# Two routings and two attentions of a small transformer: loads ahead of copies in the queue, projections ahead of set-up and of the turn

## The diff under test

In the routing without results (`route0`), SyncE issues the loads of all 8 groups first and then the stores of transposed tokens. In `route1` a group's load comes at its step as before, and the store that followed it now belongs to a group two further back. In the first attention the first step (projection of sequence 0's queries and keys, its bias and its halves) stands ahead of the bias set-up and the memsets of `member2` and `member3`. The routing's `finish` and its exponential move behind step 0. The wait for the two memsets moves to the first load that needs them. In the second attention TensorE projects the values before the turn of the previous sequence's probabilities, not after it.

```diff
@@ norm_and_route, SyncE
-            for g in range(2):
-                load_group(g, g)
-            for t in range(2, groups + 2):
-                if live(t): load_group(t, t % 2)
-                keep_turned(t - 2, t % 2)
+            if results is None:
+                for g in range(groups):
+                    load_group(g, g % 2)
+            for t in range(groups + 4):
+                if live(t) and results is not None: load_group(t, t % 2)
+                if live(t - 4): keep_turned(t - 4, t % 2)
@@ causal_attention, TensorE
+            step(FIRST)
             pe.wait_ge(b_wide_set, 1)
             nc.tensor.matmul(bank_o[:, 0:D], o_cols[:, 0:P], w_out[:], start=True, stop=True).then_inc(b_turned, 1)
-            pe.wait_ge(v_ones_set, 2)
-            for t in range(FIRST, LAST):
+            for t in range(FIRST + 1, LAST):
+                if t == 3:
+                    pe.wait_ge(v_ones_set, 2)
                 step(t)
@@ causal_attention, SyncE
             def load_for_shifted(s):
 
+                if s == 0:
+                    sp.wait_ge(q_zeroed, 2)
                 wait(sp, t_ready, UNITS * (s - 1))
@@
             sp.wait_ge(k_ones_set, 2)
-            sp.wait_ge(q_zeroed, 2)
@@ causal_attention, ScalarE
-            routing.finish_exp(nc, act, False)
             for t in range(FIRST, LAST):
                 step(t)
+                if t == 0:
+                    routing.finish_exp(nc, act, False)
@@ causal_attention, VectorE
+            step(FIRST)
             nc.vector.tensor_copy(o_cols[:, 0:P], b_v[:].to_broadcast([P, P])).then_inc(b_wide_set, 1)
+            for member in members[2:4]:
+                nc.vector.memset(member[:].bitcast(F32), 0.0).then_inc(q_zeroed, 1)
             dve.wait_ge(b_turned, 1)
             nc.vector.tensor_tensor(b_out[:], bank_o[:, 0:D], b_out[:], ALU.add).then_inc(b_all_set, 1)
-            for member in members[2:4]:
-                nc.vector.memset(member[:].bitcast(F32), 0.0).then_inc(q_zeroed, 1)
-            routing.finish(nc, dve, const, False, TAGS[0], oT[:].rearrange("p g q -> p (g q)"))
-            dve.wait_ge(b_all_set, 1)
-            for t in range(FIRST, LAST):
+            for t in range(FIRST + 1, LAST):
                 step(t)
+                if t == 0:
+                    routing.finish(nc, dve, const, False, TAGS[0], oT[:].rearrange("p g q -> p (g q)"))
+                    dve.wait_ge(b_all_set, 1)
@@ attention, TensorE
             def both(s, p):
                 project(s, p)
+                project_v(s, p)
                 turn(s - 1, 1 - p)
-                project_v(s, p)
                 scores(s, p)
                 weigh(s - 1, 1 - p)
```

## The computation

```python
x = L0_attn_encodings                                   # 32 sequences x 256 tokens x 128
xn = _layernorm(x, axis=-1)
x = x + _L0_attn_ref(xn, ...) + _L0_ffn_ref(xn, ...)    # causal attention, 16 heads; top 2 of 8 experts
xn = _layernorm(x, axis=-1)
x = x + _L1_attn_ref(xn, ...) + _L1_ffn_ref(xn, ...)    # attention, 1 head; shared + top 2 of 7 experts
return x

# L0 attention: qkv = xn @ attn_W + attn_b; softmax(mask(k q / sqrt(8))); combined @ out_W + out_b
# L0 ffn: logits = xn @ Wg.T; top 2; softmax over the two; sum of w * (gelu(xn W1 + b1) W2 + b2)
# L1 attention: softmax(q * 128 ** -0.5 @ k.T) @ v, no mask, no output projection
# L1 ffn: swiglu(shared) + sum over the top 2 of w * swiglu(expert)
```

## Baseline

| | us |
|---|---|
| median of 3 runs | 1733.64 (1732.87 to 1735.14) |
| profiled execution, its own time | 1731.3 |
| its span | 1729.6 |
| TensorE matmul busy | 1452.7 (84%) |
| VectorE busy | 1156.5 (67%) |
| ScalarE busy | 790.3 (46%) |
| GpSimd busy | 790.8 (46%) |

### One profiled run, no edit

The page is one execution under the profiler, slowest core; times in us unless marked ns, Lnnn a source line. Parts: engine busy times, 40 slices in busy tenths (PEclk is TensorE's granted clock), DMA queues, the critical chain, the costliest instruction groups (busy, mean ns, idle before and its releaser), DMA issues. The chain is left out here.

```text
span 1729.6 us, 37479 instructions
## 1 busy us (share of the span) xinstructions
PE 1452.7 (84%) x11608; PEld 1222.6 (71%) x11608; DVE 1156.5 (67%) x3281; ACT 790.3 (46%) x1631; POOL 790.8 (46%) x914
## 2 busy tenths in 40 slices
PE   2629999999999967999991344897899999996999
PEld 2625555555555537999991244776899999996999
DVE  5657766666666625767665655454788888884777
ACT  3404566566656544666552231554444444441222
POOL 1043666666666663555550076772344444442110
PEclk9999999999999988999995556999899999998999
DMA  3327666667666517888863242221767776742232
GB/s 101 100 81 203 189 190 172 178 178 193 175 179 176 163 46 225 249 250 251 247 185 118 73 152 70 85 87 45 250 217 216 218 216 215 211 149 89 82 86 60
DMA packets 190139, 275.58 MB, mean 159 GB/s; under 512 B 22944, under 2 KB 150176, under 8 KB 190048
## 3 DMA queue, kind: packets, MB, share of 16 engines
q1 hardware_dynamic: 168864, 227.42, 45.5%
q0 software_dynamic: 21184, 47.03, 8.0%
HBM read 193.29 MB, written 71.63 MB: 153 GB/s over the span
## 5 line engine op out<-in xcount | busy, mean ns | idle before, releaser
L783 POOL DMA_INDIRECT rows_out<-experts_y,experts_target x282 | 289.5, 1026 | 355.1 <-DVE experts_y L737 200.5
L1193 DVE TENSOR_REDUCE att_maxima<-att_bank_s 128x2 f32<-128x512 f32 (+1 forms) x384 | 257.4, 686 | 134.7 <-PE att_bank_s L938 134.5
L813 POOL DMA_INDIRECT rows_in<-xn,routing_slot x256 | 251.4, 982 | 145.6 <-DVE xn L314 78.6
L604 PE MATMUL experts_y_ps<-experts_pack,experts_hT 128*128 128x128 f32 x2256 | 274.7, 275 | 0.2 <-ACT experts_hT L654 0.2
L604 PEld LDWEIGHTS experts_y_ps<-experts_pack,experts_hT 128*128 128x128 f32 x2256 | 264.3, 192 | 0.4 <-issue 0.4
L593 PE MATMUL experts_hid_ps<-experts_x_high,experts_w_high 128*128 128x256 f32 x844 | 251.2, 298 | 0.0
L593 PE MATMUL experts_hid_ps<-experts_x_low,experts_w_high 128*128 128x256 f32 x844 | 239.5, 284 | 0.0
L593 PE MATMUL experts_hid_ps<-experts_x_high,experts_w_low 128*128 128x256 f32 x844 | 239.0, 283 | 0.0
L1136 ACT ACTIVATE att_probs_a<-att_bank_t 128x512 f32<-128x512 f32 x256 | 152.7, 598 | 165.1 <-PE att_bank_t L967 164.8
L967 PE MATMUL att_bank_t<-member,att_k_dense 98*128 98x512 f32 x384 | 185.6, 486 | 1.2 <-ACT att_probs_a L1136 1.1
L934 PE MATMUL att_bank_s<-member,att_q_dense 96*128 96x512 f32 x384 | 171.2, 449 | 8.5 <-DMA member<-stacks 7.8
(11 more groups left out here) (193 smaller groups left out, 3000.7 us busy)
## 6 DMA issues: line engine op xcount, KB each, us to landing
experts_pack<-in_packs SPq DMA_DIRECT2D x70, 768.0 KB, 4.5
experts_pack<-in_packs SPq DMA_DIRECT2D x71, 578.0 KB, 4.5
member<-stacks SPq DMA_DIRECT2D x256, 96.0 KB
experts_tok<-rows_in SPq DMA_DIRECT2D x141, 132.0 KB, 2.8
stacks<-att_parts SPq DMA_DIRECT2D x64, 256.0 KB
att_q_dense<-stacks SPq DMA_DIRECT2D x32, 384.0 KB
att_k_dense<-stacks SPq DMA_DIRECT2D x32, 384.0 KB
xnT<-route_xnT_now SPq DMA_DIRECT2D x16, 512.0 KB, 3.1
```

Source lines behind the costliest of these rows:

```text
L604: last = nc.tensor.matmul(y_ps[j % 2][:, s, :], hT[j % 2][:, c, s * P:(s + 1) * P], wp(j)[:, o + c * D:o + (c + 1) * D], start=(c == 0), s ...
L783: nc.gpsimd.indirect_dma_start(rows_out, at, y[j % NY][:, s, :], None).then_inc(y_out[j % NY], 16)
L813: nc.gpsimd.indirect_dma_start(rows, at, row, None).then_inc(scattered, 16)
L1193: nc.vector.reduce_max(maxima[s % 2][:, t, members[0]:members[-1] + 1, g], bank_s[u % 3][:].rearrange("p (m k) -> p m k", m=len(members)), ...
```

## Forecast, written ahead of the run

Where the change acts, the prediction took transfers and hand-overs, not TensorE, to set the pace. Savings of 22 + 6 + 21 + 8 = 57 us gave 1677 us, range 1667 to 1688 us, with the expert stages unchanged.

## On the chip

New time over old: 0.9667, so faster.

The changed kernel takes 1676.69 us (1674.82 to 1676.83, 3 runs) against 1733.64 us: a ratio of 0.9667, with a 95% interval of 0.9645 to 0.9689. The forecast was 1677 us. It is less than the 56.95 us between the medians, because the profiled execution of the kernel before (1731.3 us) was 2.3 us under its median.

A forecast was written before the change was run, and what follows sets the result against it.

The forecast's parts named there:

- First routing, forecast 22 us: First routing: with all loads ahead of the stores, VectorE's waits for loads go, giving 22 us.
- the length of a group: First routing: about 10.6 us a group becomes about 4.7 us for groups 3 and 4, 6.5 to 7.7 us for later three.
- First attention, forecast 6 us: First attention's start: the stack reaches its loads some 13 us earlier, but the gain is about 6 us.
- The step that only VectorE's idle time can go: First attention: 8.5 us of memsets and 7 us of the routing's end stay on VectorE before a maximum.
- Second routing, forecast 21 us in place of VectorE's 30: Second routing: VectorE ends 30 us earlier, but GpSimd's scatters start only 21 us earlier, so the stage gives 21 us.
- the 48 scatters close the stage: Second routing's end: GpSimd's 48 scatters, 1.28 us each, follow each other from the first numbering; VectorE already waits 9.3 us.
- Second attention, forecast 8 us: Second attention: values ahead of the turn take about 0.26 us off a 4.12 us round, 31 rounds, 8 us.
- The remaining scatters still just fit.: Second attention: the remaining 96 GpSimd scatters, 123 us, still just fit in the shortened stage.
- The clock.: Expert stages: TensorE granted half the clock for some 80 us more, giving 1757 us; slower had chance 0.02.

## Review

### Why the prediction was right

The main cause: in both routings a load stood in SyncE's program behind a store that waited for ScalarE, and VectorE idled until the load landed. These waits were 23.9 us in the first routing and 32 us in the second behind its first group. Both are gone from the changed kernel's trace; with one routing's order alone changed the kernel took 1713.02 us (19.8 us less), with the other's alone 1710.84 us (22.0 us less), together 42 of the 57 us. The rest came from an earlier start of the first attention (6.6 us alone) and from the second attention's values projected ahead of the turn (10.0 us alone, 8 us of it in that stage's trace).

The Trainium skill, page "DMA: Bandwidth & Descriptors", section "Anatomy of one DMA — SWDGE (gpsimd) path", says that "DMA engines do not wait on semaphores" and that the issuing engine's sequencer does the waiting before it dispatches. The trace agrees: with no wait between them SyncE issued all 8 loads of the first routing in 12.50 us, and before, the load of group 3 went out at 24.51 us, after the store that had waited for ScalarE.

Point by point:

- **First routing, forecast 22 us.** Right in kind, a little too large: 20.5 us in the trace, 19.8 us timed with the loads alone. The step that missed is the length of a group. The forecast had 6.5 to 7.7 us for each of the last three; they took 8.88, 6.20 and 7.58 us (24.85 and 29.70 us are the starts of groups 3 and 4, then 38.58, 44.78 and 52.36). The first two took 5.06 and 4.85 us, forecast as 4.7. Before, all five took 10.4 to 11.0 us. Behind the vanished load waits, VectorE also waits in total 2.8 us for ScalarE's roots and 5.1 us for TensorE's gate products, where it was 1.4 and 2.8 us.
- **First attention, forecast 6 us.** Right: 5.9 us in the trace, 6.6 us with that part alone; over seven traces, four with the old start and three with the new, the means are 7.6 us apart, so the 6 us may be a little low. The step that only VectorE's idle time can go was the important one. The first half-subtractions are done 13 us earlier after the routing's end, yet VectorE is busy without a wait of more than 0.8 us from 86.90 us to the first maximum at 104.38 us, with the two memsets and the routing's finish. With the two memsets given to GpSimd the maximum came at 100.08 us, still right behind the routing's finish on VectorE, and the first attention was 5.1 us shorter.
- **Second routing, forecast 21 us in place of VectorE's 30.** Right: 21.0 us in the trace, 22.0 us timed alone, while VectorE ended 32 us earlier within the stage (its wait at the stage's end grew from 9.3 to 20.8 us). The first numbering, which GpSimd's scatters wait for, came 21.1 us earlier (a wait of 57.5 us in place of 78.6). That the 48 scatters close the stage, 1.26 us each and not the forecast's 1.28, had only been inferred, from a wait whose named releaser was a barrier. With 40 scatters in this stage in place of 48 the next stage opened 10.8 us earlier, 8 times 1.26 us and a little.
- **Second attention, forecast 8 us.** Right in kind, and in size partly by luck: the forecast had 0.26 us less for each of 31 rounds, and the trace has 0.23 us (3.90 in place of 4.12 in the round shown), 7.0 us in all. The other 0.9 us of the stage's 7.9 came at its end, where the last eight output products took 1.16 us in place of 2.08; the granted clock was 0.60 from 1202.0 to 1207.5 us before and 0.88 from 1149 to 1153 us after. They are not the change's: with only one routing's order changed those products took 1.16 us as well. With the values' part alone the stage shrank by 8.1 us, the same 0.9 us among them, and the kernel took 1722.8 us.
- **"The remaining scatters still just fit."** Right, and by less than the forecast knew: its sum of scatters left out the time that passes between GpSimd's last scatter and the next stage. In the kernel with 40 scatters in the second routing the experts' first load came 11.6 us after the last scatter's end, with no engine at work in the 6.5 us before it. In the changed kernel the last scatter ends at 1136.30 us; with the same lag, an estimate, all would have landed by 1147.9 us, 5.2 us ahead of the first load of the experts.
- **The clock.** The strongest way to end slower, half the clock in the expert stages, did not happen. The granted clock was 0.50 in the second routing (the lower of TensorE's two levels, 1.2 of 2.4 GHz) and 0.97 in the first experts, both before and after.

That the sum of 1677 us met 1676.69 us to three tenths is luck. In the one pair of traces the terms were 22, 6, 21 and 8 us against 20.5, 5.9, 21.0 and 7.9, together 1.7 us too large, the expert stages took 0.8 us more, and the spans are 54.5 us apart and not 57; the medians are 56.95 us apart because the profiled execution of the kernel before was 2.3 us under its median. By the means over all traces of a stage the parts are 21.2, 7.6, 20.7 and 8.1 us: there the misses are small and opposed, up to 1.6 us. Three tenths are also closer than the 2 us between runs.

### What to carry to other kernels

A queue that issues in program order passes on every wait that stands in it: put loads whose buffers are free ahead of stores that wait for compute, and look for the signature of a load issued right behind a store while a compute engine waits for it. What such a gain is worth is capped by the next engine to close the stage: here GpSimd's scatters kept 11 of 32 us, and the sign of it before was that VectorE already waited 9.3 us at the stage's end. Moving the head of a pipeline forward pays only for the idle time of the engine that works through what is left; and work moved across a barrier leaves its own chain as long as it was: with 8 scatters moved out of the second routing that stage gave 10.8 us, and 5.9 us were left at the end of the next.

### What the runs showed of the hardware

**The lag behind GpSimd's scatters.** At the end of the second attention of the kernel with 40 scatters in the second routing, the next stage's first load came 11.6 us after the end of the last scatter on GpSimd's row; at the end of the first attention of the changed kernel it was 7.2 us (618.82 to 626.04 us), at the end of the second routing, where the program does not wait for the scatters to land, 5.0 us (1009.39 to 1014.43 us) and with 40 scatters 4.4 us (999.22 to 1003.61 us). What this time consists of was not tried.

**VectorE's copy beside a GpSimd memset.** The copy of 128x128 at the head of the first attention took 0.22 us in the changed kernel, 0.99 us before, and 0.85 us with the memsets on GpSimd. The rows of the kernel before:

```profile
102.36 1.92 POOL L1268 MEMSET att_k_dense<- 128x1024 f32 x2 [93.69 <-POOLq L77]
102.40 0.99 DVE L1241 COPY att_o_cols<-att_w 128x128 f32<-128x128 f32 x1 [1.11 <-PEq L77]
```

Half of 1.92 us is one memset, from 102.36 to 103.32 us; the copy ends at 103.39 us, just behind it. With the memsets on GpSimd the copy ends at 88.70 us, the first memset's end being near 88.6 us. The Trainium skill, page "SBUF — State Buffer", section "Terms", describes a port pair that VectorE and GpSimd take in turns for a whole instruction, so that the loser stands still. The copy's rows agree. Not every operation was held: VectorE's two half-subtractions took 0.88 us beside the 7 us of GpSimd's memsets, as they did without. The memset of 128x4096 itself took 3.5 us on GpSimd and 3.47 us on VectorE.
